# The small products of B and C on all 128 rows of TensorE, in a Mamba-2 block over an image

## Chip, cores and metric

One Trainium2 chip, 8 NeuronCores, one image of the batch of 8 on each core, all cores running the same program without exchanging anything. The metric is the device time of one execution in microseconds (us), that of the slowest core.

## The reference

The input is `x` of shape (8, 64, 64, 384). Layer 0 adds a Mamba-2 block to it, layer 1 a box-window normalisation. What matters here is the middle of layer 0, where every token has a B and a C of 16 numbers each, shared by all 12 heads:

```python
zxbcdt = xf @ W_in                      # z, xBC, dt
xBC = silu(depthwise_conv_3x3(xBC) + b_conv)
x_inner, B_state, C_state = split(xBC)  # 768, 16, 16 channels
...
Y_diag = einsum('bclhn,bcshn,bhcls,bcshp->bclhp', Cm, Bm, L, X)
states = einsum('bclhn,bhcl,bclhp->bchpn', Bm, decay_states, X)
Y_off  = einsum('bclhn,bchpn,bhcl->bclhp', Cm, states, state_decay_out)
```

So each chunk of tokens needs the product of its C with its B (tokens by tokens), and B and C with tokens on the partitions, to be scaled by the decays. The rest of the block is a layer norm, a gate silu(z) and the output projection.

## The kernel before

The 4096 tokens of an image are 8 tiles (t) of 512 tokens, each of 4 chunks (i, 0 to 3) of 128 tokens; s = 4t + i numbers the 32 chunks. After a start-up (load, group norm, dt, the first tile's conv) `walk_scan` calls one `slot(t, u, i)` for each chunk on every engine; after the last come the 8 tiles of layer 1. There is no planner: each engine's order of work is written out by hand, and semaphores join them. I call chunk i = 0 of a tile a "first chunk", and so on to the fourth.

B and C of a tile lie in `bc[:, u]` (128 x 128, fp32): partition 32g + n holds, for chunk g of the tile, channel n of B (n below 16) or of C (n from 16), and the 128 columns are the tokens of that chunk. So all four chunks of a tile share one buffer, 32 partitions each.

TensorE (PE) in a slot:
- waits for the silus of the tile and for `turned` to be free;
- in a first chunk, `move_c` (line 554): four products of 32 x 32, one for each chunk, that bring C from rows 16 to 31 of each block to rows 0 to 15 in `ring[1]`, with zeros below. ScalarE copies them to `cz` (`store_c`);
- six transposes of `conv_out` into `turned` (line 697);
- turns the chunk's B and C by a product with a piece of the identity (line 698), from the chunk's 32 partitions alone;
- in a first chunk waits for `c_stored`, then makes the 128 x 128 product of B and C (line 702), again from 32 partitions;
- then, in an order that depends on i, the projection of z (line 567), the decay sums into `ring` (line 724), the projection of xBC for the next tile (line 528, or 545 for B and C), the output projection (line 580), the transposes of the scaled C (line 732), of y (line 589), the products that sum up y (lines 670, 675, 682) and last the state's product (line 762), which has 32 columns in the weights.

All fp32 products show in the trace as two records each, transposes as one.

VectorE (DVE) in a slot: the state's update and the statistics of y of the chunk before, a part of the next tile's conv, then `bc_m`, `bc_scaled` and `x_dt` out of `turned` (lines 1277 to 1281, which wait for `x_transposed`, the product of line 702), more conv (line 1130), `mix`, more conv, and a wait for the state's product of line 762 (line 1304). Line 732 on PE waits for `x_dt`. GpSimd makes `a_tri` and the gating, ScalarE (ACT) the exps, silus and copies out of PSUM; in a first chunk `store_c` comes ahead of all its other work but one table load.

```python
                for g in range(SUBS):
                    own = slice(g * Q, (g + 1) * Q)
                    mm = e.matmul(ring[1][own, 0:P], c_sel[own], bc[own, u], start=True, stop=True, tile_position=(g * Q, g * Q))
```

Of the kernel before, what the change touches and what calls it, by code (L numbers as in the profile page):

```python
# [31 lines left out]
ACT = mybir.ActivationFunctionType  # L32

P = 128
# [3 lines left out]
HEADS, HD, NS = 12, 64, 16  # L38
# [7 lines left out]
SUBS = TT // P  # L46
# [4 lines left out]
Q = 32  # L51
HB = DI // 2
# [70 lines left out]
def build(nc, A):  # L123
    with ExitStack() as ctx:
        def sb(name, *shape, dtype=F32):
            return ctx.enter_context(nc.sbuf_tensor(name, list(shape), dtype))

        def sem(name):
            return ctx.enter_context(nc.semaphore(name))
# [12 lines left out]
        chan = sb("chan", P, 2, ZC)  # L142
        d_chan = sb("d_chan", P, ZC)
        d_diag = sb("d_diag", P, ZC, P)
        c_sel = sb("c_sel", P, Q)
        pair_mask = sb("pair_mask", SG, P)
        gained = sb("gained", SG, SJ, P)
        head_mask = sb("head_mask", SG, SG // NS)
# [4 lines left out]
        ident = sb("ident", P, P)  # L153
# [25 lines left out]
        bc_in = sb("bc_in", P, BC_ROWS, W + 2)  # L179
        bc_acc = sb("bc_acc", P, P)  # L180
        bc = sb("bc", P, 2, P)
        cz = sb("cz", P, P)
        gate = sb("gate", P, 2, ZC, HALF)
        xres = sb("xres", P, KC, HALF)
        x_hi = sb("x_hi", P, KC, TT, dtype=F32R)
# [63 lines left out]
        turned = ctx.enter_context(nc.psum_tensor("turned", [P, 2, 512], F32))  # L249
        ring_banks = ctx.enter_context(nc.psum_tensor("ring", [P, 2, 512], F32))  # L250
        ring = [ring_banks[:, i] for i in range(2)]
# [48 lines left out]
        x_transposed = sem("x_transposed")  # L300
# [6 lines left out]
        c_moved = sem("c_moved")  # L307
        c_stored = sem("c_stored")
# [78 lines left out]
        def _(e):  # L387
# [3 lines left out]
            e.memset(xb[:, :, H * W:(H + 1) * W], 0.0)  # L391
            e.memset(bc_in[:], 0.0)
            e.memset(state_diag[:], 0.0)
            e.memset(state[:], 0.0).then_inc(buffers_cleared, 1)
            e.memset(minus_half[:], -0.5).then_inc(minus_half_set, 1)
            e.memset(tiny[:], TINY).then_inc(tiny_set, 1)
# [96 lines left out]
        def _(e):  # L493
# [55 lines left out]
            def move_c(t, u):  # L549

                e.wait_ge(cs_stored, t * SUBS)
                for g in range(SUBS):
                    own = slice(g * Q, (g + 1) * Q)
                    mm = e.matmul(ring[1][own, 0:P], c_sel[own], bc[own, u], start=True, stop=True, tile_position=(g * Q, g * Q))
                mm.then_inc(c_moved, 1)

            def z_proj(t, h, q, outs, halves=(0, 1)):

# [65 lines left out]
            for c in range(XC):  # L624
                bank, at = c // 4, c % 4 * W
                for k in range(KC):
                    mm = e.matmul(y_sums[:, bank, at:at + W], w_xbc[:, k, c * P:(c + 1) * P], xb[:, k, 0:W],
                                  start=(k == 0), stop=(k == KC - 1))
# [13 lines left out]
            def slot(t, u, i, first=False, top=False, left=0):  # L642
                s = t * SUBS + i
                tok = slice(i * P, (i + 1) * P)
                rows = slice(i * Q, (i + 1) * Q)
# [31 lines left out]
                def mixed(h):  # L677

                    if h % HG == 0:
                        e.wait_ge(mix_ready, s * NG + h // HG + 1)  # L680
                    at = (h % (HEADS // 2)) * HD
                    return e.matmul(y_sums[:, h // (HEADS // 2), at:at + HD],  # L682
                                    mix[:, h // HG, (h % HG) * P:(h % HG + 1) * P],
                                    x_dt[:, i % 2, h * HD:(h + 1) * HD], start=False,
                                    stop=(h % (HEADS // 2) == HEADS // 2 - 1), skip_group_check=True)
# [8 lines left out]
                if i == 0:  # L694
                    move_c(t, u)
                for c in range(ZC):
                    e.transpose(turned[:, c // KC, (c % KC) * P:(c % KC + 1) * P], conv_out[:, u, c, tok], ident[:])  # L697
                e.matmul(turned[:, 1, HB:HB + Q], bc[rows, u], ident[rows, rows], start=True, stop=True, tile_position=(i * Q, 0),
                         skip_group_check=True)
                if i == 0:  # L700
                    e.wait_ge(c_stored, t + 1)
                e.matmul(turned[:, 0, HB:HB + P], bc[rows, u], cz[rows], start=True, stop=True, tile_position=(i * Q, 0),
                         skip_group_check=True).then_inc(x_transposed, 1)

                if i % 2 == 1:
                    z_proj(t, i // 2, 2, t * 4 if i == 3 or top else t * 4 - 2)
# [2 lines left out]
                for j in range(NG):  # L709
# [13 lines left out]
                    for part in range(2):  # L723
                        mm = e.matmul(ring[j % 2], after_r[:], a_tri[:, (s * NG + j) % 2, part], start=(part == 0),  # L724
                                      stop=(part == 1))
# [5 lines left out]
                for j in range(SJ):  # L731
                    mm = e.transpose(ring[1][0:SG, j * P:(j + 1) * P], bc_scaled[:, 1, j * SG:(j + 1) * SG], ident[:])  # L732
# [21 lines left out]
                for h in range(2 * HG, HEADS):  # L754
                    mm = mixed(h)
# [3 lines left out]
                for j in range(SJ):  # L759
                    for g in range(PAIR_GROUPS):  # L760
                        pair = j * PAIR_GROUPS + g
                        mm = e.matmul(ring[0][g * Q:(g + 1) * Q, j * P:(j + 1) * P], bc_scaled[:, 0, pair * Q:(pair + 1) * Q],  # L762
                                      x_dt[:, i % 2, pair * P:(pair + 1) * P], start=True, stop=True, tile_position=(0, g * Q),
                                      skip_group_check=True)
                mm.then_inc(state_product, 1)

            walk_scan(slot)
            end = TILES

# [68 lines left out]
        def _(e):  # L838
# [3 lines left out]
            def act(out, in_, func, **kw):  # L842
                return e.activation(out, in_, func, **kw)  # L843
# [38 lines left out]
            def store_c(t):  # L882

                e.wait_ge(c_moved, t + 1)
                act(cz[:], ring[1][:, 0:P], ACT.Copy).then_inc(c_stored, 1)

            def store_cs(s):

# [109 lines left out]
            def slot(t, u, i, first=False, top=False, left=0):  # L998
# [5 lines left out]
                if i == 0:  # L1004
                    store_c(t)
# [373 lines left out]
def layout(w_in, w_conv, b_conv, dt_bias, a_log, d_param, gamma, beta, w_out):  # L1379

    f = np.float32

    def by_partition(a, k):
        return np.ascontiguousarray(np.moveaxis(a.reshape(k, P, *a.shape[1:]), 0, 1))


    taps = w_conv.reshape(TAPS, -1).T
    wc = np.concatenate([taps[0:DI], np.tile(taps[DI:], (SUBS, 1))])
    bc = np.concatenate([b_conv[0:DI], np.tile(b_conv[DI:], SUBS)])
    w_dt = np.zeros((C, Q), f)  # L1390
    w_dt[:, 0:HEADS] = w_in[:, 2 * DI + 2 * NS:]
    chan = np.stack([gamma.reshape(ZC, P), beta.reshape(ZC, P)])
    k, m = np.arange(P)[:, None], np.arange(P)[None, :]
    ch, grp = np.arange(C), np.arange(GROUPS)
    to_group = (ch[:, None] // GC == grp[None, :]).astype(f)
    lo, hi = WIN_W // 2, WIN_W - WIN_W // 2 - 1
    band_w = ((k // W == m // W) & (k >= m - lo) & (k <= m + hi)).astype(f)
    count = band_w.sum(0, keepdims=True)
    lo, hi = WIN_C // 2, WIN_C - WIN_C // 2 - 1
    band = ((ch[:, None] >= ch[None, :] - lo) & (ch[:, None] <= ch[None, :] + hi)).astype(f)  # L1400
    band_c = np.zeros((P, KC, BANDC), f)
    for n in range(KC):
        band_c[:, n, 0:BAND_HI[n] - BAND_LO[n]] = band[n * P:(n + 1) * P, BAND_LO[n]:BAND_HI[n]]
    return {
        "w_xbc": by_partition(w_in[:, DI:2 * DI], KC), "w_bc": by_partition(w_in[:, 2 * DI:2 * DI + Q], KC), **{f"w_z{n}": w_in[n * P:(n + 1) * P, 0:DI] for n in range(KC)},
        "w_dt": by_partition(w_dt, KC), "w_out": by_partition(w_out, ZC),
        "w_conv": by_partition(wc, XC + 1), "b_conv": by_partition(bc, XC + 1),
        "chan": np.ascontiguousarray(chan.transpose(2, 0, 1)),
        "d_chan": by_partition(np.repeat(d_param, HD), ZC),
        "head_mask": (np.arange(SG)[:, None] // NS == np.arange(SG // NS)[None, :]).astype(f),  # L1410
        "c_sel": ((k % Q == m[:, 0:Q] + NS) & (m[:, 0:Q] < NS)).astype(f),
        "pair_mask": (k[0:SG] % Q // NS == m // HD).astype(f),
        "dt_bias": np.tile(dt_bias, (P, 1)), "neg_a": np.tile(a_log, (P, 1)),
        "upto": (k <= m).astype(f), "after": (k > m).astype(f), "ones": np.ones((P, P), f),
        "ident": np.eye(P, dtype=f), "to_group": by_partition(to_group, KC),
        "from_group": np.ascontiguousarray(to_group.T), "band_w": band_w, "band_wn": band_w * count, "band_c": band_c,
    }
# [20 lines left out]
```

## Time and profile before

| | |
|---|---|
| median of 3 runs | 918.56 us (918.45 to 936.22) |
| profiled execution, its own time | 919.42 us |
| its span on the slowest core (core 2) | 917.7 us; the other cores 913.2 to 917.1 |
| busy on core 2: PE, PE weight loads, DVE, ACT, POOL | 811.7, 699.4, 717.6, 556.9, 382.8 us |
| chain that ended last, by engine | PE 75%, DVE 14%, SP's queue 3%, ACT 3% |
| scan (32 slots) on core 2 | from 110.8 to about 764 us |

The span is from the first to the last instruction of the core. The profiled execution's time is 1.7 us above the span of its slowest core, and 0.9 us above the median of the runs. "PEld" is the weight load of PE, which runs beside the products. Busy times of PE are modelled and overlap, so the distance between starts says more than a duration.

### The profile page before, as it was taken

What the parts mean: (1) busy time and instruction counts of PE and PEld (TensorE: products, weight loads), DVE (VectorE), ACT (ScalarE), POOL (GpSimd) and SP (SyncE); (2) the same over time, 40 slices, a digit from 0 to 9 for tenths busy, and PEclk for the clock granted to TensorE, in tenths of its full rate; (3) what the DMA queues carried; (4) which work ended last, traced back from release to release, by engine and by line L of the source; (5) the groups of instructions that cost most, each with busy time, mean ns of one, the idle gap of its engine ahead of it and who ended that gap; (6) DMA issues with size and microseconds to landing.
All of it is one profiled execution on the core that took longest, in us unless ns stands there. A gap on an engine that the chain in (4) does not pass through costs nothing.

```text
span 917.7 us, 15114 instructions; the slowest of 8 cores (913.2 to 917.7 us)
## 1 busy us (share of the span) xinstructions
PE 811.7 (88%) x5690; PEld 699.4 (76%) x5690; DVE 717.6 (78%) x1128; ACT 556.9 (61%) x1080; POOL 382.8 (42%) x397
## 2 busy tenths in 40 slices
PE   0394398999999999999999999999999898699996
PEld 0242286888888888878888888888778787599995
DVE  4689889979779897989788798979884431378996
ACT  0145547685765766576766766675755653178885
POOL 2109226245434443443453355344434521046655
PEclk9998599999999999999999999999999998699998
DMA  8700000000000000000000000000000000001111
GB/s 252 219 1 0 1 1 1 1 19 1 18 1 19 1 19 18 2 18 1 19 1 18 1 19 17 2 19 1 18 1 19 16 2 23 16 35 62 61 53 69
DMA packets 17911, 24.42 MB, mean 27 GB/s; under 512 B 2832, under 2 KB 14128, under 8 KB 17584
## 3 DMA queue, kind: packets, MB, share of 16 engines
q1 hardware_dynamic: 17840, 23.46, 8.2%
q8 instruction: 46, 0.75, 0.4%
q14 instruction: 25, 0.20, 0.1%
HBM read 17.16 MB, written 6.29 MB: 26 GB/s over the span
## 4 chain that ended last, share of the span: by engine, by line
PE 75%; DVE 14%; SPq 3%; ACT 3%; issue 3%; DMA 1%; POOL 1%; DVEq 0%; POOLq 0%; ACTq 0%
PE proj L580 12%; PE proj L567 10%; PE proj L528 9%; PE y_sums L682 8%; DVE conv_out L1130 7%; PE turned L803 5%; PE y_sums L670 4%; PE y_sums L675 4%; PE ring L724 4%; PE ring L813 3%; PE y_sums L813 2%; PE turned L589 2%; PE turned L697 2%; PE ring L762 2%; SPq L360 2%
## 5 line engine op out<-in xcount | busy, mean ns | idle before, releaser
L1130 DVE SCALAR_TENSOR_TENSOR conv_out<-conv_in,w_conv,conv_out 128x512 f32<-128x512 f32 x368 | 303.1, 885 | 0.0
L436 POOL TENSOR_SCALAR_AFFINE_SELECT a_tri<-a_hi 128x512 fp32r<-128x512 f32 x96 | 74.2, 773 | 177.7 <-PE ring L724 177.7
L418 POOL TENSOR_TENSOR gate<-gate,y_affine 128x768 f32<-128x768 f32 x32 | 77.2, 2413 | 129.1 <-ACT y_affine L843 129.1
L580 PE MATMUL proj<-gate,w_out 128*128 128x256 f32 x540 | 127.2, 386 | 0.0
L580 PEld LDWEIGHTS proj<-gate,w_out 128*128 128x128 f32 x540 | 101.4, 192 | 13.5
L682 PEld LDWEIGHTS y_sums<-x_dt,mix 128*128 128x128 f32 x768 | 98.2, 192 | 10.0
L682 PE MATMUL y_sums<-x_dt,mix 128*128 128x64 f32 x768 | 95.9, 268 | 0.0
L1304 DVE TENSOR_TENSOR gained<-ring,pair_mask 96x256 f32<-96x256 f32 x32 | 13.4, 418 | 103.1 <-PE ring L762 103.1
L843 ACT ACT_TABLE_LOAD x66 | 84.7, 1283 | 2.5 <-PEq L1430 1.3
L436 POOL TENSOR_SCALAR_AFFINE_SELECT a_tri<-a_lo 128x512 fp32r<-128x512 f32 x96 | 80.9, 843 | 0.0
L843 ACT ACTIVATE gate<-proj 128x512 f32<-128x512 f32 x48 | 28.4, 592 | 82.4 <-PE proj L567 82.4
L843 ACT ACTIVATE mix<-ring 128x512 f32<-128x512 f32 x96 | 53.8, 592 | 32.7 <-PE ring L724 32.7
L843 ACT ACTIVATE y_affine<-turned,chan 128x128 f32<-128x128 f32 x192 | 70.2, 463 | 1.0 <-PE turned L589 1.0
L1293 DVE TENSOR_TENSOR mix<-mix,bc_m 128x512 f32<-128x512 f32 x96 | 66.1, 740 | 5.1 <-ACT mix L843 5.0
L724 PE MATMUL ring<-a_tri,after_r 128*128 128x512 f32 x192 | 59.5, 419 | 8.4 <-ACT mix L843 5.5
L423 POOL TENSOR_TENSOR xz_lo<-xb,xz_hi 128x768 fp32r<-128x768 f32 x15 | 29.5, 1965 | 83.6 <-ACT xz_hi L843 83.6
L843 ACT ACTIVATE cs<-ring 96x256 f32<-96x256 f32 x32 | 12.2, 381 | 78.2 <-PE ring L732 78.2
L567 PE MATMUL proj<-xz_hi,w_z_hi 128*128 128x256 f32 x288 | 54.0, 296 | 0.0
L803 PE MATMUL turned<-xres,conv_out 128*128 128x128 f32 x384 | 50.2, 282 | 0.4 <-ACT conv_out L843 0.4
L843 ACT ACTIVATE conv_out<-proj 128x384 f32<-128x384 f32 x86 | 36.3, 493 | 22.2 <-PE proj L794 22.2
L567 PE MATMUL proj<-xz_hi,w_z_lo 128*128 128x256 f32 x288 | 49.7, 280 | 0.0
L567 PE MATMUL proj<-xz_lo,w_z_hi 128*128 128x256 f32 x288 | 49.6, 280 | 0.0
(172 smaller groups left out, 1817.9 us busy)
## 6 DMA issues: line engine op xcount, KB each, us to landing
xb<-in_x SPq DMA_DIRECT2D x8, 768.0 KB, 13.5
xres<-in_x SPq DMA_DIRECT2D x16, 384.0 KB, 3.5
out<-gate SPq DMA_DIRECT2D x32, 192.0 KB, 1.9
gate<-in_w_xbc SPq DMA_DIRECT2D x1, 1152.0 KB, 11.4
w_out<-in_w_out SPq DMA_DIRECT2D x1, 1152.0 KB, 10.6
x_dt<-in_w_z SPq DMA_DIRECT2D x2, 384.0 KB, 6.9
y<-in_w_z SPq DMA_DIRECT2D x1, 384.0 KB, 8.3
xres<-in_band_c SPq DMA_DIRECT2D x1, 220.5 KB, 2.7
```

The source lines that it names most:

```text
L418: e.tensor_tensor(v, v, y_affine[:], ALU.mult).then_inc(rows_gated, 1)
L436: e.affine_select(a_tri[:, n % 2, part].rearrange("p (h l) -> p h l", h=HG), a.unsqueeze(2).to_broadcast([P, HG, P]), pattern=[[0, HG], [1 ...
L528: mm = e.matmul(proj[0][:], w[:, k, c * P:(c + 1) * P], x[:, k], start=(n == 0 and k == 0), stop=(n == len(parts) - 1 and k == KC - 1))
L567: mm = e.matmul(proj[1][:, c * HALF:(c + 1) * HALF], w[:, k, (2 * q + c) * P:(2 * q + c + 1) * P], x[:, k], start=(n == 0 and k == 0), sto ...
L580: mm = e.matmul(proj[1][:, n * HALF:(n + 1) * HALF], w_out[:, k, m * P:(m + 1) * P], gate[:, h, k], start=(k == 0), stop=(k == ZC - 1))
L682: return e.matmul(y_sums[:, h // (HEADS // 2), at:at + HD], mix[:, h // HG, (h % HG) * P:(h % HG + 1) * P], x_dt[:, i % 2, h * HD:(h + 1) ...
L724: mm = e.matmul(ring[j % 2], after_r[:], a_tri[:, (s * NG + j) % 2, part], start=(part == 0), stop=(part == 1))
L803: mm = e.matmul(turned[:, n, k * P:(k + 1) * P], src[:, i % 2, k * P:(k + 1) * P], band, start=True, stop=True)
L813: mm = e.matmul(l1_sums(i)[:, n, BAND_LO[k]:BAND_HI[k]], src[:, i % 2, k * P:(k + 1) * P], band_c[:, k, 0:BAND_HI[k] - BAND_LO[k]], start= ...
L843: return e.activation(out, in_, func, **kw)
L1130: e.scalar_tensor_tensor(out=acc, in0=conv_in[:, c, dy:ROWS + dy, dx:dx + W], scalar=w_conv[:, c, tap:tap + 1], in1=acc, op0=ALU.mult, op1 ...
L1293: e.tensor_tensor(v, v, bc_m[:].unsqueeze(1).to_broadcast([P, HG, P]), ALU.mult).then_inc(mix_ready, 1)
```

## The change

`cz` becomes 128 x 4 x 128, cleared once at the start by GpSimd; block g of it holds the moved C of chunk g in partitions 32g to 32g + 31 and zeros elsewhere. `c_sel` becomes a 128 x 128 block-diagonal matrix (loaded from memory, 64 KB in place of 16), so `move_c` is one product in place of four. The products of lines 698 and 702 read all of `bc[:, u]`: the first is selected by the chunk's 32 columns of the identity, the second by the zeros of `cz[:, i]`. `store_c` makes four copies of 32 partitions in place of one of 128. Nothing else changes, nor do the semaphores.

```diff
-        c_sel = sb("c_sel", P, Q)
+        c_sel = sb("c_sel", P, P)
-        cz = sb("cz", P, P)
+        cz = sb("cz", P, SUBS, P)
             e.memset(state_diag[:], 0.0)
+            e.memset(cz[:], 0.0)
             e.memset(state[:], 0.0).then_inc(buffers_cleared, 1)
             def move_c(t, u):
                 e.wait_ge(cs_stored, t * SUBS)
-                for g in range(SUBS):
-                    own = slice(g * Q, (g + 1) * Q)
-                    mm = e.matmul(ring[1][own, 0:P], c_sel[own], bc[own, u], start=True, stop=True, tile_position=(g * Q, g * Q))
-                mm.then_inc(c_moved, 1)
+                e.matmul(ring[1][:, 0:P], c_sel[:], bc[:, u], start=True, stop=True).then_inc(c_moved, 1)
-                e.matmul(turned[:, 1, HB:HB + Q], bc[rows, u], ident[rows, rows], start=True, stop=True, tile_position=(i * Q, 0),
-                         skip_group_check=True)
+                e.matmul(turned[:, 1, HB:HB + Q], bc[:, u], ident[:, rows], start=True, stop=True, skip_group_check=True)
                 if i == 0:
                     e.wait_ge(c_stored, t + 1)
-                e.matmul(turned[:, 0, HB:HB + P], bc[rows, u], cz[rows], start=True, stop=True, tile_position=(i * Q, 0),
-                         skip_group_check=True).then_inc(x_transposed, 1)
+                e.matmul(turned[:, 0, HB:HB + P], bc[:, u], cz[:, i], start=True, stop=True, skip_group_check=True
+                         ).then_inc(x_transposed, 1)
             def store_c(t):
                 e.wait_ge(c_moved, t + 1)
-                act(cz[:], ring[1][:, 0:P], ACT.Copy).then_inc(c_stored, 1)
+                for g in range(SUBS):
+                    own = slice(g * Q, (g + 1) * Q)
+                    a = act(cz[own, g], ring[1][own, 0:P], ACT.Copy)
+                a.then_inc(c_stored, 1)
-        "c_sel": ((k % Q == m[:, 0:Q] + NS) & (m[:, 0:Q] < NS)).astype(f),
+        "c_sel": ((k // Q == m // Q) & (k % Q == m % Q + NS) & (m % Q < NS)).astype(f),
```

## Rows read from the trace of the kernel before

**Rows 1.** Stretch of scan: us; busy PE, PEld, DVE, ACT, POOL; clock; DMA share, GB/s.

```profile
200.00:400.00 200.00, 197.67 (x1360) 170.62 (x1359) 171.09 (x299) 135.12 (x263) 88.91 (x88) 1.00 0.03 9
```

**Rows 2.** Start, length: third chunk in the chain of waits; fourth chunk in time.

```profile
241.99 0.87 DVE x_dt L1281
...
242.91 0.42 PE ring L732 x2
```

```profile
262.37 0.95 DVE L1281 TENSOR_TENSOR x_dt<-turned,dt 128x768 f32<-128x768 f32 x1
```

```profile
264.20 0.38 PE L732 MATMUL ring<-ident,bc_scaled 128*96 128x128 f32 x2
```

**Rows 3.** Waits from 190 to 690 us: total, times, longest.

```profile
DVE gained L1304 <- PE ring L762: 65.3, 19, 5.0
...
PE ring L732 <- DVE x_dt L1281: 7.0, 6, 1.2
```

**Rows 4.** PE in order of time, head of a second chunk: start, length.

```profile
211.07 0.88 PE L697 MATMUL turned<-ident,conv_out 128*128 128x128 f32 x6
...
212.12 0.46 PE L702 MATMUL turned<-cz,bc 32*128 32x128 f32 x2
212.52 0.62 PE L567 MATMUL proj<-xz_hi,w_z_hi 128*128 128x256 f32 x3
212.98 0.52 PE L567 MATMUL proj<-xz_lo,w_z_hi 128*128 128x256 f32 x3
213.33 0.52 PE L567 MATMUL proj<-xz_hi,w_z_lo 128*128 128x256 f32 x3
```

**Rows 5.** PE's weight loads at the same place.

```profile
211.88 0.29 PEld L698 LDWEIGHTS turned<-ident,bc 32*128 32x128 f32 x2 [0.17 <-issue]
```

**Rows 6.** PE in order of time, middle of a third chunk.

```profile
243.17 0.82 PE L589 MATMUL turned<-ident,y 128*128 128x128 f32 x6
243.82 1.50 PE L670 MATMUL y_sums<-d_diag,conv_out 128*128 128x128 f32 x12
245.16 1.46 PE L675 MATMUL y_sums<-state_diag,cs 96*128 96x384 f32 x4
```

**Rows 7.** PE in order of time, head of a first chunk.

```profile
192.52 0.42 PE L554 MATMUL ring<-bc,c_sel 32*32 32x128 f32 x8
192.87 0.87 PE L697 MATMUL turned<-ident,conv_out 128*128 128x128 f32 x6
...
193.92 0.46 PE L702 MATMUL turned<-cz,bc 32*128 32x128 f32 x2
194.31 1.20 PE L724 MATMUL ring<-a_tri,after_r 128*128 128x512 f32 x4
```

**Rows 8.** ScalarE in order of time, the same first chunk.

```profile
193.00 0.28 ACT L843 ACTIVATE cz<-ring 128x128 f32<-128x128 f32 x1 [1.68 <-PE ring L554]
193.18 1.32 ACT L843 ACTIVATE conv_out<-conv_in,w_conv 128x512 f32<-128x512 f32 x2
...
200.74 1.25 ACT L843 ACTIVATE state_diag<-state 32x256 f32<-32x256 f32 x3
```

**Rows 9.** PE and a stretch's clock in the first tile.

```profile
140.51 0.42 PE L732 MATMUL ring<-ident,bc_scaled 128*96 128x128 f32 x2 [0.93 <-DVE x_dt L1281]
...
152.77 2.03 PE L724 MATMUL ring<-a_tri,after_r 128*128 128x512 f32 x4 [1.00 <-DVE gained L1304]
```

```profile
152.70:154.70 2.00, 1.93 (x4) 1.11 (x4) 1.90 (x7) 0.60 (x1) 0.68 (x2) 0.54 0.00 0
```

**Rows 10.** The start: waits for the constants, DMA rate, and a clear on POOL.

```profile
PE proj L515 <- DMA w_out<-in_w_out: 8.1, 1, 8.1
```

```profile
38.00:42.50 4.50, 0.04 (x1) 0.04 (x1) 4.50 (x3) 0.06 (x1) 0.02 (x1) 1.00 0.49 174
```

```profile
4.83 0.74 POOL L393 MEMSET state_diag<- 96x768 f32 x1
...
34.72 0.87 POOL L402 TENSOR_TENSOR g_rstd<-g_var,minus_half 128x3 f32<-128x3 f32 x1 [28.83 <-DVE g_var L1115]
```

## The prediction

> **What bounds the kernel now.** I read the page's shares and its chain of waits first, then the stretches, then the waits, then PE in order of time. The reader should see in the stretches that PE is busy for 197.67 of 200 us in the middle of the scan, at a granted clock of 1.00 (its 2.4 GHz level), with DVE at 171.09 and everything else far below [rows 1]. PE's order is fixed and it hardly idles, so time taken from PE in the scan comes off the end, unless PE then waits for somebody. The waits say for whom: from 190 to 690 us PE waited for DVE's `x_dt` at line 732, 6 times, 7.0 us in all, and DVE in its turn had to wait for PE's state product 19 times in 24 slots [rows 3]. In order of time the 6 waits are all in the third chunk of a tile, one each. There the chain of waits leaves PE: from the end of the state product of the second chunk it goes through DVE (state, statistics, conv, `bc_m`, `bc_scaled`, `x_dt`) to line 732, which starts at 242.91, right behind `x_dt` [rows 2]. What PE does between line 762 and line 732 in a third chunk is therefore already free of charge, and making it shorter brings nothing.
>
> **Part 1, the products of lines 698 and 702, every slot.** What they cost is not their own four records but also what stands around them. In a second chunk the six transposes start at 211.07; the projection of z starts at 212.52, its second group of three at 212.98, its third at 213.33 [rows 4]. A group of three runs 0.35 us when nothing disturbs it, so the first group, which took 0.46, lost 0.11; counted from there PE was really free for it at 212.98 - 0.355 = 212.625, and transposes plus both products took 1.555 us. The weight loads show where it goes: PE's loader sits idle 0.17 us before line 698, where the product goes from 128 rows to 32 [rows 5]; 0.40 us pass from the first record of line 702 to the next product that is again on 128 rows, for two records.
>
> After the change all of this is on 128 rows and 128 columns. Six transposes followed by a 128-row product take 243.82 - 243.17 = 0.65 us, and twelve records of a 128 x 128 fp32 product 245.16 - 243.82 = 1.34 us, so 0.112 each [rows 6]. The stretch becomes 0.65, plus 0.06 for the slower first transpose behind line 762, which keeps its 32-column weights and so its own gap, plus 4 x 0.112 = 0.45: 1.16 us. The saving is 1.555 - 1.16 = 0.40 us a slot. Bounds: 0.2 if the gap before line 698 stays (it may belong to the end of the transposes and not to the change of rows), 0.5 if the 32-column product is cheaper than 0.112 a record.
>
> The row shows gaps at each change between 128 and 32 rows [rows 4, 5]. The Trainium skill, TensorEngine Tiling (Array Packing), Key Properties, says that changing the tiling mode drains the engine; by that rule the gaps go with the mode and the 0.40 stands.
>
> **Part 2, which slots keep it.** Fourth chunks, 8 slots: `x_dt` ends at 263.32 and line 732 starts at 264.20, so 0.4 fits in [rows 2]; kept. Second chunks, 8 slots: PE has the same output projection ahead of line 732 and DVE less ahead of `x_dt` (no conv of B and C), and no wait is counted there [rows 3]; kept, except in the first tile, where line 732 waits 0.93 us for DVE [rows 9]. Third chunks, 8 slots: nothing in tiles 1 to 6, by rows 2 (the wait, 7.0/6 = 1.17 us now, grows to about 1.56), nothing in the first tile, where PE waits for DVE's `gained` 1.00 us right behind line 702 [rows 9]; kept in the last tile, where DVE has no conv. That is 8 + 7 + 1 = 16 slots, 16 x 0.40 = 6.4 us.
>
> **Part 3, first chunks, 8 slots.** Here `move_c` and the copy come in. Now: line 554 at 192.52, line 702 at 193.92, line 724 at 194.31, with some 0.1 us lost at its head as in rows 4, so PE is back at work 1.89 us after 192.52 [rows 7]. `move_c` itself goes from 8 records in 0.35 us to two of 0.112 with 0.05 for a cold first record, 0.27 us: 0.08 less. With that, six transposes and line 698, PE would be at line 702 at 0.27 + 0.65 + 0.22 = 1.15 us in place of 1.40. But line 702 waits for `c_stored`, and that comes later. The single copy starts 0.48 us after line 554 and ends at 0.76 [rows 7, 8]; the last record of the new product starts and ends at about the same time as the last of the eight, so I keep 0.48. Each further copy adds one distance from start to start: at least 0.18 us (193.00 to 193.18, from the `cz` copy to the next one [rows 8]); at most 0.30, from the copies of `state` on 32 partitions, 0.42 each for 256 elements (1.25 us for three) less 0.11 for half the elements. So `c_stored` falls at 0.76 + 3 x 0.18 = 1.30 to 0.76 + 3 x 0.30 = 1.66 us. PE waits 0.2 to 0.6 us, starts line 702 0.05 behind the semaphore with 0.1 of a cold start, and after 0.22 is through: at 1.67 to 2.03 us, against 1.89 now. A first chunk gains 0.22 or loses 0.14; I take the middle, 0.04, as neither row is nearer in all respects (the first has the source and size, the second the partitions). 8 x 0.04 = 0.3 us.
>
> What is queued behind the wait on PE is everything of the slot; behind the copies on ACT stand two first taps and the exps. The third pair of line 724, the first on PE that needs an exp, comes only behind the nine products of line 528, so the 3 x 0.18 to 3 x 0.30 = 0.5 to 0.9 us more on ACT is covered; without the cover it would cost just that in 8 slots. DVE takes `bc_m` up in a first chunk behind the state, the statistics and an addition of the output, so it doesn't see when line 702 ended.
>
> There is a rule that speaks against this part. The eight records of line 554 start 0.35/8 = 0.044 us apart, where full-size ones start 0.112 apart [rows 6, 7]: four small tiles do run partly beside each other. The Trainium skill, TensorE: Matmul & The Clock Gate, Part 3, puts such tiles about 4 ns apart, so that giving them up would cost. The trace has 0.35 us for all four against 0.27 for one full product, so here it pays by the row; by the page's spacing, as an estimate, the four would be nearly as short as one and 8 first chunks would lose about 1 us of the sum.
>
> **Part 4, the start.** POOL's new clear has 512 elements a partition; 768 took 0.74 us [rows 10], so 0.5. It moves `buffers_cleared` by as much, and POOL then waits 28.83 us for DVE, so it costs nothing; uncovered it would be 0.5. `c_sel` is 48 KB larger. It lies ahead of the last constant, `w_out`, for which PE waited 8.1 us, and that chain reaches the end through DVE. At the 174 GB/s of that stretch [rows 10] 48 KB are 0.28 us; it may be nothing, as the number of rows stays 128. I take 0.2.
>
> **The sum.** 6.4 + 0.3 - 0.2 = 6.5 us. Against the profiled execution's own 919.42 us that is 912.9; the median of the runs is 0.9 lower, so I forecast 918.56 - 6.5 = 912.1 us.
>
> **The rivals.**
> *Everything is kept.* If DVE is not what holds the third chunks (its conv steps run beside POOL's work and stretch with it, so a shift could relax them), and first chunks end at the fast bound with a saving of 0.5, the 22 slots that are not first chunks or held in the first tile give 22 x 0.5, the first chunks 8 x 0.25, the start -0.2: 12.8 us, 905.8. For it: DVE is busy 171 of 200 us, so there is some room. Against: line 732 starts right behind `x_dt` in third chunks [rows 1 to 3].
>
> *The change does only half of what it says.* The gap before line 698 stays, as it belongs to the transposes, and the copies lie at the slow bound: 16 x 0.2 - 8 x 0.14 - 0.3 = 1.8 us: 916.8. For it: the loader also idles before line 697. Against: behind line 589 in rows 6 transposes run into products with no such gap.
>
> *The clock falls, and the kernel is slower.* In the first tile PE waited 1.00 us behind line 702 of a third chunk, and the next four records of line 724 took 2.03 us in place of 1.20, at a granted clock of 0.54, its 1.2 GHz level [rows 7, 9]: 0.8 us, and I put as much again on what follows until the clock is back, 1.5 us for a fall in all. The change lengthens the waits of 1.17 us in third chunks to about 1.56 and puts new ones into first chunks. If each of the 7 later tiles has one fall, 10.5 us are lost and 6.5 won: 922.6. It decides from 5 falls on (7.5 us). For it: that row. Against: the clock stayed at 1.00 over 200 us with two such waits in them [rows 1, 3].
>
> **How the numbers follow.** Chances: forecast 0.57, everything kept 0.13, half 0.20, clock 0.10. The range takes in the forecast with its bounds (from 1.8 us, the second rival's sum, to 16 x 0.5 + 8 x 0.22 = 9.8 us: 908.8 to 916.8) and the first rival, with some 0.7 us at either end for the landing of the constants, and leaves the clock's out: 905 to 917.5. A change of 2%, about what a measurement of this kernel can tell from none, is 18.4 us; removing both products of lines 698 and 702 altogether would save 1.555 - 0.71 = 0.85 us in 32 slots, or 27 us, before any wait, so faster by over 2% gets 0.02. Slower by over 2% would want over 12 falls of the clock on top of losing the gain: 0.02. The rest, 0.96, is within 2%.
>
> **What would show it.** In the profile after: line 697 to the next 128-row product 1.16 us of start distance in second and fourth chunks, with no idle of the loader before line 698; third chunks with a wait of about 1.56 us for `x_dt` and the same distance from line 762 to line 732; four `cz` copies 0.18 to 0.30 us apart and PE idle before line 702 in first chunks; a tile of four chunks shorter by about 0.85 us; clock 1.00 after 200 us. I am wrong if the gap before line 698 stays, if third chunks get shorter too, or if stretches of the scan show the lower clock.

## The result: 0.4% slower, and the profile after

The changed kernel takes 921.76 us (median of six runs, 921.26 to 922.85) where the kernel before takes 918.51 (median of four, 918.35 to 918.76), so 3.3 us more; the ratio is 1.0038, with a 95% interval of 1.0026 to 1.0049. The forecast was 912.1 with a range of 905 to 917.5. The profiled execution took 921.29 us; its slowest core is core 5 with a span of 919.6 us (the eight cores: 915.6 to 919.6), at a mean granted clock of 0.955, where core 2 of before had 0.961. Some runs have cores at a lower clock for their whole length; no time below is of such a run, and no span or row of such a core.

TensorE (PE) in order of time at the head of a second chunk, core 5 of the changed kernel; it answers to [rows 4] (lines 695, 696, 699, 565 are the old 697, 698, 702, 567):

```profile
207.37 0.88 PE L695 MATMUL turned<-ident,conv_out 128*128 128x128 f32 x6
208.08 0.31 PE L696 MATMUL turned<-ident,bc 128*128 128x32 f32 x2
208.22 0.47 PE L699 MATMUL turned<-cz,bc 128*128 128x128 f32 x2
208.44 0.60 PE L565 MATMUL proj<-xz_hi,w_z_hi 128*128 128x256 f32 x3
208.88 0.52 PE L565 MATMUL proj<-xz_lo,w_z_hi 128*128 128x256 f32 x3
```

From the first transpose to the second group of the z projection are 1.51 us where [rows 4] had 1.91. The saving of 0.40 us a slot is there, and the loader no longer sits idle before the product that turns B and C, where [rows 5] had 0.17 us:

```profile
207.97 0.30 PEld L696 LDWEIGHTS turned<-ident,bc 128*128 128x128 f32 x2
```

The time was lost elsewhere. PE in a third chunk of the same core, around line 729 (the old 732), which waits for `x_dt`:

```profile
239.24 0.42 PE L729 MATMUL ring<-ident,bc_scaled 128*96 128x128 f32 x2 [1.95 <-DVE x_dt L1281]
239.50 0.92 PE L587 MATMUL turned<-ident,y 128*128 128x128 f32 x6
240.22 2.76 PE L668 MATMUL y_sums<-d_diag,conv_out 128*128 128x128 f32 x12
242.78 1.81 PE L673 MATMUL y_sums<-state_diag,cs 96*128 96x384 f32 x4
```

Two things differ from [rows 2, 6]: the wait is 1.95 us, not 1.17, and the twelve products behind it last 2.76 us, not 1.50. The stretches say why (us; then busy PE, PEld, DVE, ACT, POOL; then PE's granted clock):

```profile
200.00:400.00 200.00, 195.28 (x1354) 170.57 (x1353) 174.38 (x298) 135.02 (x265) 87.79 (x87) 0.99 0.03 9
400.00:600.00 200.00, 193.36 (x1339) 168.51 (x1338) 175.45 (x307) 133.23 (x259) 85.70 (x94) 0.98 0.04 11
```

```profile
240.20:242.80 2.60, 2.60 (x15) 2.60 (x14) 2.60 (x5) 2.55 (x6) 0.00 (x0) 0.50 0.00 0
```

Behind the wait PE runs at its 1.2 GHz level (0.50) through these 2.6 us; [rows 1] had 1.00 throughout. I call this a fall of the clock. Tiles 1 to 6 on eight cores have 48 third chunks. In 29 of them (three on cores 0, 1 and 6, four on the others) the twelve products at line 668 last over 2.3 us, behind a wait of 1.95; in the kernel before they last 1.50 in all 48, behind a wait of 1.17.

The kernel before has falls of its own at another place, later than the stretch whose clock the prediction read. From the last chunk of tile 6 on, PE waits three times on each core 1.83 us for ScalarE's `mix` at line 724. Here is the first of them on core 2, and a stretch behind it:

```profile
674.39 0.73 PE L724 MATMUL ring<-a_tri,after_r 128*128 128x512 f32 x2 [1.83 <-ACT mix L843]
```

```profile
675.10:678.50 3.40, 3.40 (x10) 2.65 (x9) 3.27 (x7) 1.48 (x2) 1.75 (x3) 0.50 0.00 0
```

Behind 11 of these 24 waits the clock falls in the kernel before, and behind 15 of 24 in the changed one. So the slowest core of the changed kernel (core 5) has six falls from 160 to 765 us, four behind `x_dt` and two behind `mix`, and core 2 of before has one.

The longer wait for `x_dt` comes from VectorE (DVE) and GpSimd (POOL). Both in order of time in this third chunk:

```profile
234.18 3.47 DVE L1130 SCALAR_TENSOR_TENSOR conv_out<-conv_in,w_conv,conv_out 128x512 f32<-128x512 f32 x4
237.57 0.28 DVE L1277 TENSOR_TENSOR bc_m<-turned,upto 128x128 f32<-128x128 f32 x1
...
238.24 0.94 DVE L1281 TENSOR_TENSOR x_dt<-turned,dt 128x768 f32<-128x768 f32 x1
```

```profile
232.70 0.63 POOL L437 TENSOR_SCALAR_AFFINE_SELECT a_tri<-a_hi 128x512 fp32r<-128x512 f32 x1 [4.39 <-PE ring L721]
...
234.92 1.16 POOL L437 TENSOR_SCALAR_AFFINE_SELECT a_tri<-a_hi 128x512 fp32r<-128x512 f32 x1
236.03 1.08 POOL L437 TENSOR_SCALAR_AFFINE_SELECT a_tri<-a_lo 128x512 fp32r<-128x512 f32 x1
237.07 1.08 POOL L437 TENSOR_SCALAR_AFFINE_SELECT a_tri<-a_hi 128x512 fp32r<-128x512 f32 x1
238.10 0.63 POOL L437 TENSOR_SCALAR_AFFINE_SELECT a_tri<-a_lo 128x512 fp32r<-128x512 f32 x1
```

And the same place in the kernel before:

```profile
238.23 3.10 DVE L1130 SCALAR_TENSOR_TENSOR conv_out<-conv_in,w_conv,conv_out 128x512 f32<-128x512 f32 x4
```

```profile
237.16 0.64 POOL L436 TENSOR_SCALAR_AFFINE_SELECT a_tri<-a_hi 128x512 fp32r<-128x512 f32 x1 [4.47 <-PE ring L724]
...
239.63 1.16 POOL L436 TENSOR_SCALAR_AFFINE_SELECT a_tri<-a_hi 128x512 fp32r<-128x512 f32 x1
240.74 1.08 POOL L436 TENSOR_SCALAR_AFFINE_SELECT a_tri<-a_lo 128x512 fp32r<-128x512 f32 x1
241.78 0.63 POOL L436 TENSOR_SCALAR_AFFINE_SELECT a_tri<-a_hi 128x512 fp32r<-128x512 f32 x1
```

A conv step takes 0.74 us alone and 1.12 beside one of POOL's selects, which then takes 1.08 to 1.16 in place of 0.63. POOL's first select waits for PE's decay sums (line 721, the old 724), which now come earlier. Before, two selects lay beside the four steps; now POOL starts them 0.74 us after the first conv step, not 1.40, and three do. One more slowed step costs 1.12 - 0.74 = 0.38 us, the difference of 3.47 and 3.10. So the wait has grown by 0.40 (PE is earlier) and by 0.38 (`x_dt` is later).

First chunks: ScalarE's (ACT) copies and PE, the answer to [rows 7, 8]:

```profile
189.24 1.11 ACT L840 ACTIVATE cz<-ring 32x128 f32<-32x128 f32 x4 [1.71 <-PE ring L553]
```

```profile
188.71 0.49 PE L553 MATMUL ring<-bc,c_sel 128*128 128x128 f32 x2
189.04 0.82 PE L695 MATMUL turned<-ident,conv_out 128*128 128x128 f32 x6
189.69 0.31 PE L696 MATMUL turned<-ident,bc 128*128 128x32 f32 x2
190.40 0.49 PE L699 MATMUL turned<-cz,bc 128*128 128x128 f32 x2 [0.40 <-ACT cz L840]
190.65 1.18 PE L721 MATMUL ring<-a_tri,after_r 128*128 128x512 f32 x4
```

The copies end 1.64 us after line 553, at the slow end of my 1.30 to 1.66, and line 721 starts after 1.94 us, against 1.79 before.

A tile, as distances from one start of line 732 (729) to the next, core 2 of before and core 5 of after:

| from, to | before | after |
|---|---|---|
| first to second chunk | 23.38 us | 23.02 |
| second to third | 19.49 | 19.87 |
| third to fourth | 21.29 | 20.87; 22.55 with a fall of the clock |
| fourth to next first | 19.02 | 19.10 |
| sum | 83.18 | 82.86; 84.54 with a fall |

A tile without a fall gains 0.3 us, one with a fall loses 1.4.

At the head of the scan PE comes out of an idle stretch of 11 us at the lower clock. Core 2 of before and core 5 of after, from the move of C on:

```profile
110.80:118.70 7.90, 7.89 (x29) 5.99 (x30) 5.07 (x8) 3.02 (x6) 3.40 (x4) 0.50 0.00 0
```

```profile
109.40:113.80 4.40, 4.23 (x16) 3.81 (x17) 1.54 (x4) 2.55 (x7) 0.17 (x1) 0.50 0.00 0
113.80:118.70 4.90, 4.90 (x32) 4.36 (x31) 4.90 (x6) 2.30 (x5) 4.90 (x6) 1.00 0.00 0
```

On the eight cores the clock is back 7.0 to 8.7 us after the move of C in the kernel before, and 4.2 to 5.3 us after it in the changed kernel (6.9 on core 6). From the move to line 732 (729) of this first slot it is 10.7 to 11.4 us before, 9.2 to 9.7 after (10.4 on core 6).

### The profile page after: what moved, and what is told of

Same layout as the page of the kernel before. It is cut to its first block, busy times and chain, and to the rows that moved or that the text cites. A ratio compares the mean times of both kernels' runs of the same rounds, so it can differ in the third digit from the quotient of the medians.

```text
span 919.6 us, 15043 instructions; the slowest of 8 cores (915.6 to 919.6 us)
## 1 busy us (share of the span) xinstructions
PE 805.3 (88%) x5642; PEld 703.0 (76%) x5642; DVE 729.2 (79%) x1128; ACT 564.1 (61%) x1104; POOL 383.6 (42%) x398
## 4 chain that ended last, share of the span: by engine, by line
PE 73%; DVE 14%; ACT 4%; issue 3%; SPq 3%; DMA 1%; POOL 1%; DVEq 0%; POOLq 0%; ACTq 0%
PE proj L578 13%; PE proj L565 9%; PE proj L529 9%; PE y_sums L680 8%; DVE conv_out L1130 7%; PE turned L800 5%; PE y_sums L668 5%; PE y_sums L673 4%; PE ring L721 3%; PE ring L810 3%; PE y_sums L810 2%; PE turned L587 2%; PE ring L759 2%; SPq L360 1%; PE turned L695 1%
## 5 line engine op out<-in xcount | busy, mean ns | idle before, releaser
L1130 DVE SCALAR_TENSOR_TENSOR conv_out<-conv_in,w_conv,conv_out 128x512 f32<-128x512 f32 x368 | 316.1, 920 | 0.0
L437 POOL TENSOR_SCALAR_AFFINE_SELECT a_tri<-a_hi 128x512 fp32r<-128x512 f32 x96 | 80.0, 833 | 175.5 <-PE ring L721 175.5
L668 PEld LDWEIGHTS y_sums<-d_diag,conv_out 128*128 128x128 f32 x384 | 51.4, 207 | 1.7
L668 PE MATMUL y_sums<-d_diag,conv_out 128*128 128x128 f32 x384 | 52.7, 291 | 0.0
```

What stands on the lines that cost most here:

```text
L437: e.affine_select(a_tri[:, n % 2, part].rearrange("p (h l) -> p h l", h=HG), a.unsqueeze(2).to_broadcast([P, HG, P]), pattern=[[0, HG], [1 ...
L668: return e.matmul(y_sums[:, c // KC, (c % KC) * P:(c % KC + 1) * P], conv_out[:, u, c, tok], d_diag[:, c], start=(c % KC == 0), stop=False ...
L1130: e.scalar_tensor_tensor(out=acc, in0=conv_in[:, c, dy:ROWS + dy, dx:dx + W], scalar=w_conv[:, c, tap:tap + 1], in1=acc, op0=ALU.mult, op1 ...
```

## The experiments

Each time stands beside that of the kernel before on the same chip, both as medians. Where no ratio stands, there were too few runs for an interval.

**1. The products alone: the old move of C.**

```diff
 def move_c(t, u):
-    e.matmul(ring[1][:, 0:P], c_sel[:], bc[:, u], start=True, stop=True).then_inc(c_moved, 1)
+    for g in range(SUBS):
+        own = slice(g * Q, (g + 1) * Q)
+        mm = e.matmul(ring[1][own, 0:P], c_sel[own], bc[own, u], ..., tile_position=(g * Q, g * Q))
+    mm.then_inc(c_moved, 1)
```

> The two products of B and C on 128 rows and the padded copies stay, the move of C goes back to four 32 x 32 products. Theory (the third chunk's wait for x_dt, grown from 1.17 to 1.95 us by the shorter products, lets TensorE's clock fall): the products alone do it, so waits of about 1.95 us and falls in three to five of the six middle tiles, 1.4 to 1.7 us each; first chunks lose another 0.1 us: 921.8 to 923 us. Rival (the block-diagonal move of C costs the time): about 914 us.

Measured: 922.16 us against 917.49, ratio 1.005 (1.0032 to 1.0068). On core 0, the slowest, the six waits are 1.93 to 1.94 us and four are followed by the lower clock; on all eight cores it is 29 of 48. The loss is in the products' part. So is the gain at the head of the scan: the clock is back 4.0 to 5.0 us after the move on five cores, 6.5 to 7.1 on three.

**2. The move of C alone: one product, one copy, products on 32 rows.**

```diff
 def move_c(t, u):
-    for g in range(SUBS):
-        own = slice(g * Q, (g + 1) * Q)
-        mm = e.matmul(ring[1][own, 0:P], c_sel[own], bc[own, u], ..., tile_position=(g * Q, g * Q))
-    mm.then_inc(c_moved, 1)
+    e.matmul(ring[1][:, 0:P], c_sel[:], bc[:, u], start=True, stop=True).then_inc(c_moved, 1)
```

> Only the move of C is one 128-row product; one copy, the old cz, the two products on 32 rows as before. Theory: waits of 1.17 us as before, no falls, first chunks 0.1 us shorter: 917.5 to 918.7 us. Rival (the move costs the time): 921 us or more.

Measured: 915.78 us against 917.49, ratio 0.998 (0.997 to 0.999), so 1.7 us faster, more than I had expected; waits of 1.20 us for `x_dt`, with no fall behind any of the 48. The first chunk's part of a tile is 18.90 us in place of 19.01, which is 0.8 us in seven tiles. The other 0.9 has a candidate: behind the 24 waits for `mix` the trace of this run has two falls where the kernel before has 11. One trace of each doesn't show that this is the rule. At the head of the scan the clock is back after 7.2 to 8.7 us, as before.

**3. The old products in third chunks only.**

```diff
+tiled = i == 2
+own = rows if tiled else slice(0, P)
+at = dict(tile_position=(i * Q, 0)) if tiled else {}
-e.matmul(turned[:, 1, HB:HB + Q], bc[:, u], ident[:, rows], ...)
+e.matmul(turned[:, 1, HB:HB + Q], bc[own, u], ident[own, rows], ..., **at)
-e.matmul(turned[:, 0, HB:HB + P], bc[:, u], cz[:, i], ...)
+e.matmul(turned[:, 0, HB:HB + P], bc[own, u], cz[own, i], ..., **at)
```

> As the changed kernel, but third chunks (i = 2) make their two products on 32 rows, as before. Theory: the wait in third chunks is back at 1.17 us, the conv steps ahead of x_dt take 3.10 us again in place of 3.47, the clock never falls in tiles 1 to 6, and second and fourth chunks keep 0.36 and 0.42 us each: 912.5 to 914.5 us. Rival (the loss comes from first chunks or from the start, not from third chunks): 918 us or more.

Measured: 911.04 us against 917.49, ratio 0.9929 (0.9912 to 0.9947), somewhat faster than expected. Making eight of 32 chunks slower on PE again takes some 10 us off the changed kernel. PE in a third chunk and the clock of two stretches, core 3:

```profile
239.52 0.42 PE L732 MATMUL ring<-ident,bc_scaled 128*96 128x128 f32 x2 [1.20 <-DVE x_dt L1284]
```

```profile
200.00:400.00 200.00, 196.79 (x1374) 170.76 (x1376) 175.33 (x305) 136.37 (x267) 88.46 (x89) 1.00 0.03 9
400.00:600.00 200.00, 195.59 (x1368) 170.45 (x1361) 174.87 (x307) 138.30 (x271) 87.60 (x94) 1.00 0.04 11
```

From second to third chunk it is 19.51 us again, and no fall follows any of the 48 waits of 1.20 us. Four falls of 1.68 us on core 5 of the changed kernel and six times 0.37 make 8.9 of the 10 us.

**4. The wait filled with work that nothing needs.**

```diff
+e.wait_ge(decay_exps_ready, s * NG + 2)
+if i == 2 and left:
+    for _ in range(8):
+        e.matmul(ring[1][:, 0:P], ident[:], ident[:], start=True, stop=True)
 e.wait_ge(x_transposed_read, START + s + 1)
-e.wait_ge(decay_exps_ready, s * NG + 2)
```

> As the changed kernel, with eight 128 x 128 products of the identity with itself added in third chunks of tiles 0 to 6 ahead of the wait for x_dt, into a bank that is written over after it (1.8 us of work that nothing needs, inside a wait of 1.95). Theory: the work fills the wait, the clock does not fall, and four or five falls of 1.4 to 1.7 us on each core are saved: 914 to 916 us, faster with more work. Rival (the slow stretches behind the wait have another cause, or the length of the wait itself is all that counts): 921.5 us or more.

Measured: 915.24 us against 917.49, ratio 0.9975 (0.9963 to 0.9987), so some 5.8 us less than the changed kernel by the two ratios. Core 6:

```profile
236.72 1.95 PE L729 MATMUL ring<-ident 128*128 128x128 f32 x16
238.83 0.42 PE L732 MATMUL ring<-ident,bc_scaled 128*96 128x128 f32 x2 [0.16 <-DVE x_dt L1284]
239.09 0.82 PE L587 MATMUL turned<-ident,y 128*128 128x128 f32 x6
239.74 1.50 PE L668 MATMUL y_sums<-d_diag,conv_out 128*128 128x128 f32 x12
```

`x_dt` is as late as in the changed kernel (19.87 us from second to third chunk), only PE is not idle meanwhile, and the clock holds (1.00 from 200 to 600 us). This separates the two terms: the idle engine costs the falls, and what the late `x_dt` costs is still there.

**5. Full-width products in third chunks, but the decay sums 0.45 us later.**

```diff
 if j == 0:
     e.wait_ge(state_gain, s)
+    if i == 2:
+        for _ in range(2):
+            e.matmul(ring[0][:, 0:P], ident[:], ident[:], start=True, stop=True)
```

> As the changed kernel, with two 128 x 128 products of the identity with itself added in third chunks between line 699 and the first decay sum of line 721 (0.45 us of work that nothing needs, as much as the wider products save). Theory (x_dt comes 0.38 us later because the decay sums, and with them GpSimd's a_tri, start earlier and lie beside more of VectorE's conv steps): from line 729 of the second chunk to that of the third 19.5 us in place of 19.87, the wait back at 1.2 us, no falls of the clock: 911 to 913 us, as with the old products in third chunks. Rival (the wider products as such delay x_dt or upset the clock): 915 us or more, and 19.87 us stays.

Measured: 912.05 us in one run, beside 916.88 to 917.50 for the kernel before. The conv steps and POOL on core 4:

```profile
235.12 3.10 DVE L1133 SCALAR_TENSOR_TENSOR conv_out<-conv_in,w_conv,conv_out 128x512 f32<-128x512 f32 x4
```

```profile
236.52 1.16 POOL L437 TENSOR_SCALAR_AFFINE_SELECT a_tri<-a_hi 128x512 fp32r<-128x512 f32 x1
237.63 1.08 POOL L437 TENSOR_SCALAR_AFFINE_SELECT a_tri<-a_lo 128x512 fp32r<-128x512 f32 x1
238.67 0.63 POOL L437 TENSOR_SCALAR_AFFINE_SELECT a_tri<-a_hi 128x512 fp32r<-128x512 f32 x1
```

POOL starts 1.40 us behind the first conv step, as before, two selects lie beside the steps, four steps take 3.10 us, second to third chunk 19.51, the wait is 1.13, and no fall follows it in any of 48 cases. So it is not the width of the products that makes `x_dt` late, but when line 721 lets POOL go.

**6. The kernel before, with `x_dt` made later.**

```diff
 conv_part(0)
+if i == 2 and left:
+    e.tensor_scalar(y_affine_probe[:], conv_in[:, 0, 2:ROWS + 2, 1:W + 1], 1.0, None, ALU.mult)
```

> The kernel before, with one more VectorE operation of 128 x 512 elements in third chunks of tiles 0 to 6 ahead of bc_m, whose result nothing reads. TensorE's work is that of before. Theory: the wait for x_dt grows from 1.17 to 1.6 to 1.95 us, the clock falls behind it in three to five of the six middle tiles at 1.4 to 1.7 us each, on top of 0.4 to 0.75 us in each of seven tiles: 925 to 929 us. Rival (a longer wait alone does not let the clock fall; the slow stretches belong to the wide products): 920 to 922.5 us.

Measured: 931.16 us in one run, beside 916.88 to 917.50: some 13.8 more. The added operation took more than I had allowed, 0.78 us net (second to third chunk 20.27 us against 19.49). Core 3:

```profile
242.32 0.42 PE L733 MATMUL ring<-ident,bc_scaled 128*96 128x128 f32 x2 [1.92 <-DVE x_dt L1284]
242.58 0.96 PE L590 MATMUL turned<-ident,y 128*128 128x128 f32 x6
243.33 2.77 PE L671 MATMUL y_sums<-d_diag,conv_out 128*128 128x128 f32 x12
```

Five of the six middle waits on this core are followed by a fall, 40 of 48 on all cores; third to fourth chunk is then 22.95 us, without a fall 21.31. 7 x 0.78 + 5 x 1.65 = 13.7 us. The old products on 32 rows meet the same falls once the wait is 1.92 us.

**7. Two conv steps moved behind `x_dt` in the third chunk.**

```diff
-    [[(1, 12, TPP)], [(2, 0, 2)], [(2, 2, 7)], [(2, 7, 10)]],
+    [[(1, 12, 14)], [(1, 14, TPP), (2, 0, 2)], [(2, 2, 7)], [(2, 7, 10)]],
```

> The changed kernel, with two of the four conv steps that VectorE does ahead of x_dt in third chunks put behind it. Theory: x_dt comes at least 1.5 us earlier, the wait shrinks to 0 to 0.4 us, no falls; each middle tile is 1.5 to 2 us shorter besides the falls: 901 to 906 us. Rival (VectorE is the bound and the wait comes back at another place, as line 1304 or the silus of the next tile): 912 us or more.

There is no time of a whole run to compare; six of its cores span 898.4 to 903.1 us, against 915.6 to 919.6 for the changed kernel. There is no fall before the last tile, but the wait didn't vanish: second to third chunk is 17.81 us, third to fourth 21.77 in place of 20.87. VectorE now brings its steps into the fourth chunk, where PE waits 0.23 to 0.34 us. Half of the rival was right.

**8. The same, and the first chunk's product waits for the first copy of C alone.**

```diff
-    e.wait_ge(c_stored, t + 1)
+    e.wait_ge(c_stored, t * SUBS + 1)
...
 if j == 1:
     e.wait_ge(cs_stored, s)
+    if i == 0:
+        e.wait_ge(c_stored, (t + 1) * SUBS)
...
-    a = act(cz[own, g], ring[1][own, 0:P], ACT.Copy)
-a.then_inc(c_stored, 1)
+    act(cz[own, g], ring[1][own, 0:P], ACT.Copy).then_inc(c_stored, 1)
```

> As the one before, and in first chunks the product of B and C waits only for the first of the four copies of C (all that cz block 0 needs), the second decay sum for all four. Theory: TensorE no longer waits 0.40 us, and a cold start less, ahead of line 699 in first chunks: 0.4 to 0.6 us in 8 slots less than with the conv steps moved alone, 897.5 to 902.5 us. Rival (the wait just moves to the second decay sum): no difference to the one before.

Measured: 900.36 us in one run, beside 916.88 to 917.50. From line 553 to line 731 (the old 732) in a first chunk it is 7.04 us, against 7.64 in the changed kernel and 7.52 before.

**9. Two conv steps moved into the second chunk, on the kernel before.**

```diff
-    [[(0, 14, TPP), (1, 0, 3)], [(1, 3, 6)], [(1, 6, 10)], [(1, 10, 12)]],
-    [[(1, 12, TPP)], [(2, 0, 2)], [(2, 2, 7)], [(2, 7, 10)]],
+    [[(0, 14, TPP), (1, 0, 3)], [(1, 3, 6)], [(1, 6, 10)], [(1, 10, 14)]],
+    [[(1, 14, TPP)], [(2, 0, 2)], [(2, 2, 7)], [(2, 7, 10)]],
```

> The kernel before, with two conv steps of each tile moved from ahead of x_dt in the third chunk to the end of the second chunk's conv, where VectorE waits 4 us for line 762. Theory: the wait of 1.17 us in six third chunks goes, nothing comes in its place: 7 to 9 us less than the kernel before, 908.5 to 910.5 us where the kernel before is at 917.5. Rival (VectorE's total binds): under 3 us.

Measured: 911.13 us against 917.48, ratio 0.9932 (0.9918 to 0.9945). No wait for `x_dt` from 190 to 690 us; a tile is 81.82 us in place of 83.18. That is 6.2 us by the ratio, not quite the 7 to 9 I had put; six tiles at 1.36 us less would be 8.2. The other 2 us are in the first tile. There PE now waits 2.33 us for `gained` behind line 702 of the third chunk, where [rows 9] had 1.00, and on cores 0, 2, 3 and 6, the four slowest, the clock falls behind it: second to third chunk is 21.5 to 21.6 us, against 19.24 on core 2 of before and 18.8 to 18.9 on the four cores without a fall.

**10. The same move on the changed kernel.**

> The changed kernel with the same move of two conv steps. With no wait for x_dt in third chunks the change now gets what its shorter products save in second, third and fourth chunks of all tiles (24 x 0.40 less the first tile's two) less what first chunks lose (0.1 each): 7 to 9 us under the kernel before with the same move, 900 to 903 us. Rival (the products save nothing by themselves): the same time as that kernel or more.

Again there is no time of a whole run to compare. Six of its cores span 895.6 to 899.0 us, all eight of run 9's kernel 901.1 to 909.1. A tile is 80.79 us against 81.82: with the wait gone the change gives 1.03 us a tile, where 3 x 0.40 less the first chunk's 0.1 would be 1.1.

**11. All of it: the changed kernel, the conv steps in the second chunk, the first copy alone.**

> As the one before, and the first chunk's product of B and C waits only for the first copy of C. 0.5 to 0.6 us in 7 or 8 slots less: 896 to 899 us, the fastest of all. Rival: no difference to the one before.

Measured: 898.36 and 898.45 us in two runs against 917.48, ratio 0.9793 (0.9775 to 0.9811), the fastest of all; the interval lies on both sides of 2%. PE at the head of a first chunk, core 3:

```profile
191.11 0.49 PE L553 MATMUL ring<-bc,c_sel 128*128 128x128 f32 x2
191.44 0.82 PE L695 MATMUL turned<-ident,conv_out 128*128 128x128 f32 x6
192.09 0.31 PE L696 MATMUL turned<-ident,bc 128*128 128x32 f32 x2
192.23 0.47 PE L699 MATMUL turned<-cz,bc 128*128 128x128 f32 x2
```

Line 699 starts 1.12 us after line 553 (1.69 in the changed kernel, 1.40 for the old line 702 in [rows 7]).

## Why the prediction was wrong

**The price of the products (part 1)** was right: 0.40 us a slot, in the second chunk from 1.91 to 1.51. Two errors inside it cancel: the four records take 0.36 us and not 0.45, and the z group behind them still loses the 0.09 that I took as won (0.44 in place of 0.355). The gap before line 698 went with the change of rows. The Trainium skill, TensorEngine Tiling (Array Packing), Key Properties, says that a change of tiling mode drains the engine, and this trace agrees.

**Which slots keep it (part 2)** is the step that failed. Second and fourth chunks kept 0.36 and 0.42 us, as forecast, and so did the third chunk of the last tile (0.41). For the other third chunks I wrote "nothing", with the wait grown to about 1.56 us, and both halves of that were too good. First, `x_dt` was taken as fixed. It is not: POOL's selects are let go by PE's decay sums, so a faster PE moved them onto one more conv step (0.37 us in each of six tiles, 2.2 in all; run 5 undoes exactly this). The chain from line 762 to line 732 had PE in it after all, through POOL. Second, a wait that is "free of charge" for the chain was not free for PE's clock. At 1.17 us it fell in none of 48 cases, at 1.95 in 29 of 48, for 1.68 us each; runs 3 and 4 take these falls away, run 6 makes them in the old kernel.

**The rival of the clock** had the right mechanism, at a chance of 0.10. Its time (922.6) is nearly right in part by luck: a fall costs 1.68 us and not 1.5, the slowest core has four behind `x_dt` and not seven, and the late `x_dt`, one more fall behind `mix` and the shorter first slot were in no sum of mine. I set it low because the clock had held through waits of 1.17 us. That was evidence on waits of 1.17 us only. I had read the clock from 200 to 400 us; past 670 us the same trace has 24 waits of 1.83 us, with falls behind 11. Length alone doesn't decide either: behind the wait of 1.00 us in the first tile [rows 9] the clock falls on three of eight cores, and in the changed kernel, where this wait is 1.6 us, on none.

**First chunks (part 3)**: `c_stored` came at 1.64 us, by the row with the partitions (0.28 us from copy to copy), not by the middle. They lost 0.08 us each rather than gaining 0.04. The move of C by itself gains 0.11 us in a first chunk (run 2), but not for the reason that I gave. The 0.044 us between the records of line 554 was a mean over two unlike distances: the four small products start 6 to 7 ns apart, and their second records 133 ns after the first ones. The Trainium skill, TensorE: Matmul & The Clock Gate, Part 3, puts such tiles about 4 ns apart, and the trace is near that. What the one product saves lies behind the tiles: from the last of their records to the first transpose pass 0.20 us, where it is 0.11 now, and that transpose takes 0.17 us to the next, where it is 0.11 now.

**The start (part 4)**: PE waited 8.7 us for the constants in place of 8.1 and yet the scan began at 109.4 us, not 110.8. Cores of one run differ by more (107.0 to 111.2 in the kernel before), so the 0.2 us can't be seen. What no part had is the first slot, shorter by some 1.6 us (median of the cores), most of it because the clock comes back earlier. Run 1 has this too, run 2 doesn't, so it comes with the products on 128 rows; by what they bring the clock back isn't shown.

The sum with the measured sizes, core 5 of after against core 2 of before, from line 732 of the first chunk to that of the last:

| | us |
|---|---|
| second chunks | -2.6 |
| fourth chunks | -3.1 |
| third chunks: six with a later `x_dt`, then the first and the last tile's | +2.3 - 0.6 |
| first chunks | +0.6 |
| five more falls at 1.68, four behind `x_dt` and one behind `mix` | +8.4 |
| together; measured (634.2 to 639.2) | +5.0; +5.1 |

Ahead of that stands the first slot, 1.8 us shorter on these two cores, and a scan that began 1.4 us earlier, as it may on any core. That leaves 1.9 us between their spans. The medians of the runs moved by 3.3.

## What to carry to other kernels

Before calling a wait free, ask how much longer the edit makes it and what the engine's clock does behind it: a saving on TensorE that ends in a longer wait can cost more than it saves, and work that nothing needs can be faster than idling. Engines that the faster one sets free will start earlier and may come to lie beside the very operations that the chain waits for. Read the clock over the whole span of the trace before taking it as steady: here the falls that told against the forecast stood past the stretch that was read. Where the profile shows a wait behind a partner with slack elsewhere (here VectorE waits 4.0 us for line 762 in the second chunk), move that partner's work first; the change was worth 1 us a tile only after that.

## What the runs showed that I had not expected

- A conv step of VectorE with two SBUF inputs and a select of GpSimd side by side take 1.12 and 1.08 to 1.16 us, alone 0.74 and 0.63. So a pair takes 1.1 us, which is less than one after the other (0.74 + 0.63 = 1.37) and far more than the longer of the two. The Trainium skill, SBUF — State Buffer, section "SBUF: two separate sides", describes a port pair that the two share and that is held for a whole instruction; the direction agrees, but if the recorded times shut each other out in full, a pair would take 1.37.
- Copies of 32 partitions on ScalarE follow each other at 0.28 us, four in 1.11 us, while one of 128 partitions takes 0.28: here the number of copies counted, not their partitions.
- The granted clock fell after idle stretches of 1.92 to 1.95 us in some tiles and not in others with the same wait to 0.01 us (29 of 48 in the changed kernel, 40 of 48 in run 6), and after 1.83 us in 11 and 15 of 24. After 1.13 to 1.20 us in third chunks it never did (four kernels, 48 cases each). What decides between like waits is left open here; filling the stretch removed the falls.
- At the head of the scan the clock came back some 3 us sooner when the small products ran on 128 rows and not on 32 (changed kernel and run 1 against the kernel before and run 2).
